# Two blocks of attention and MLP on one image per core: the products around the first transposes, whose results nobody reads

## The diff under test

The numbers of the first norm become 0 and 0: TensorE makes no product ahead of the first four transposes (3 before) and none behind them (2 before). The other three norms keep theirs.

```diff
-BUSY = ((3, 2), (6, 0), (5, 0), (6, 0))
+BUSY = ((0, 0), (6, 0), (5, 0), (6, 0))
```

## The program it belongs to

```python
# block 0: windows of 14 x 14 (padded), 12 heads of 16
xn = _layer_norm(x, norm1_w, norm1_b)
qkv = win(xn).reshape(Bn, N, D) @ qkv_w + qkv_b
attn = softmax(einsum(q * scale, k) + rel_h + rel_w)
x = shortcut + einsum(attn, v) @ proj_w + proj_b
x = x + gelu(_layer_norm(x) @ fc1_w + fc1_b) @ fc2_w + fc2_b
# block 1: one window of 16 x 16, 12 heads of 48, the same steps with tanh gelu
```

## Where the time went without the edit

| | |
|---|---|
| median of 3 runs | 139.77 us (139.37 to 140.02) |
| the profiled execution | 140.06 us, span of its slowest core 138.2 us |
| spans of cores 0 to 3, granted clock | 127.6 to 128.6 us, 1.00 |
| spans of cores 4 to 7, granted clock | 137.0 to 138.2 us, 0.83 |
| TensorE busy, of the span | 124.3 us, 90% |
| VectorE, ScalarE, GpSimd busy | 60%, 57%, 47% |

### Profiler output for the unedited kernel

One profiled execution on the slowest core, in us unless ns is written; L12 is line 12 of the kernel. 1 busy time (PEld: TensorE's weight loads), 2 busy tenths in 40 slices (PEclk: granted clock), 3 DMA queues, 4 the chain that ended last, 5 costly groups with the idle time before them and its releaser, 6 DMA issues.

```text
span 138.2 us, 2488 instructions; the slowest of 8 cores (127.6 to 138.2 us)
## 1 busy us (share of the span) xinstructions
PE 124.3 (90%) x903; PEld 103.8 (75%) x903; DVE 83.5 (60%) x213; ACT 78.8 (57%) x202; POOL 65.0 (47%) x89
## 2 busy tenths in 40 slices
PE   0688699989979889899999999999999999899992
PEld 0558698878657648669996998988868876496991
DVE  4469966687756734389657474697667554266002
ACT  3669769878873866059911668659675160004700
POOL 8303489357573383049943399404673283005000
PEclk9999988888888875888888888888888888888888
DMA  4799999892000000000000000000000000000001
GB/s 106 132 323 328 315 349 354 165 230 84 9 0 0 0 5 0 0 0 0 5 0 0 0 0 0 5 2 0 2 5 0 0 0 0 5 0 0 0 0 57
DMA packets 2732, 8.57 MB, mean 62 GB/s; under 512 B 288, under 2 KB 1184, under 8 KB 2720
## 3 DMA queue, kind: packets, MB, share of 16 engines
q1 hardware_dynamic: 2720, 8.42, 21.1%
HBM read 8.22 MB, written 0.20 MB: 61 GB/s over the span
## 4 chain that ended last, share of the span: by engine, by line
PE 79%; DVE 7%; ACT 4%; issue 3%; POOL 3%; DMA 2%; SPq 0%; DVEq 0%; ACTq 0%
PE bank L363 18%; PE bank L280 10%; PE bank L615 7%; PE bank L395 7%; PE bank L519 6%; PE bank L940 5%; PE bank L929 5%; PE bank L915 4%; PE bank L749 4%; PE bank L922 3%; POOL probs L507 3%; DVE w0qk_low L1184 2%; PE bank L766 2%; DMA pack<-in_pack 2%; PE bank L722 2%
## 5 line engine op out<-in xcount | busy, mean ns | idle before, releaser
L507 POOL TENSOR_TENSOR probs<-probs,rsum 112x448 f32<-112x448 f32 (+2 forms) x30 | 25.1, 846 | 26.5 <-DVE rsum L946 14.9
L466 ACT ACTIVATE probs<-bank,nmax 112x224 f32<-112x224 f32 (+1 forms) x48 | 21.5, 467 | 5.1 <-DVE nmax L453 5.1
L453 DVE TENSOR_REDUCE nmax<-bank 112x2 f32<-112x448 f32 (+2 forms) x30 | 17.0, 603 | 7.1 <-PE bank L922 4.2
L280 PE MATMUL bank<-pack 128*128 128x256 f32 x52 | 16.6, 478 | 4.5 <-DMA pack<-in_pack 4.5
L280 PEld LDWEIGHTS bank<-pack 128*128 128x128 f32 x52 | 12.3, 244 | 6.4 <-DMA pack<-in_pack 4.5
L234 POOL TENSOR_TENSOR lnrs<-lnve,mhalf 128x1 f32<-128x1 f32 x8 | 4.7, 594 | 17.4 <-DVE lnve L229 17.4
L648 DVE TENSOR_TENSOR rel<-bank,rel_part 64x384 fp32r<-64x384 f32 x16 | 8.9, 555 | 6.4 <-ACT rel_part L641 6.2
L487 ACT COPY PT<-bank 112x448 f32<-112x448 f32 (+1 forms) x10 | 5.5, 554 | 12.0 <-PE bank L749 6.4
L641 ACT ACTIVATE rel_part<-bank,pack 64x384 fp32r<-64x384 f32 x16 | 10.0, 622 | 4.0 <-PE bank L615 3.4
L487 DVE COPY PT<-bank 128x512 f32<-128x512 f32 (+1 forms) x14 | 9.0, 658 | 5.2 <-PE bank L749 4.9
L295 ACT CAST xnH<-bank 128x256 fp32r<-128x256 f32 x6 | 1.9, 375 | 17.9 <-PE bank L288 17.9
(11 more groups left out here) (170 smaller groups left out, 339.0 us busy)
## 6 DMA issues: line engine op xcount, KB each, us to landing
fc<-in_fc SPq DMA_DIRECT2D x2, 768.0 KB, 14.5
fc<-in_fc SPq DMA_DIRECT2D x2, 576.0 KB, 18.3
wk<-in_wk SPq DMA_DIRECT2D x1, 768.0 KB, 12.8
wq<-in_wq SPq DMA_DIRECT2D x1, 768.0 KB, 14.1
hot_whole<-in_hot SPq DMA_DIRECT2D x1, 672.0 KB, 8.7
wqkv<-in_wqkv SPq DMA_DIRECT2D x1, 576.0 KB, 7.3
wv<-in_wv SPq DMA_DIRECT2D x1, 576.0 KB, 14.8
wo<-in_wo SPq DMA_DIRECT2D x1, 576.0 KB, 18.3
```

Source lines behind the costliest of these rows:

```text
L280: nc.tensor.matmul(to[:, 0:T], ident, pack[:, 0:T], start=True, stop=True)
L453: nc.vector.tensor_reduce(nmax[0:view.shape[0], u % RING, 0:view.shape[1]], view, AX.X, ALU.max, negate=True)\
L466: nc.scalar.activation(probs[u % PROBS][0:rows, t, 0:cols], view[:, t, :], ACT.Exp, bias=nmax[0:rows, u % RING, t:t + 1], accum_out=esum[0 ...
L507: nc.gpsimd.tensor_tensor(view, view, scale.broadcast_to(list(view.shape)), ALU.mult).then_inc(self.scaled, 1)
```

## On the chip

Faster: a run takes 6.4% less time than it did.

The changed kernel took 130.89 us (median of 4 runs, 130.60 to 131.22), the kernel before 139.9 us in the same measurement (4 runs, 139.37 to 140.25): a ratio of 0.936, interval 0.932 to 0.940. The forecast was 140.5 us, slower.

The account below looks back on a forecast made before the run. The prediction took the weight load, then VectorE's splits, to bound the front. Half-speed loss less slack gave 0.5 to 1.3 us, less 0.1, about +0.75 us on 139.77: 140.5 us, range 139.5 to 141.3.

Parts of the forecast that it names:

- the base: Whole kernel: the 139.77 us of the kernel before, to which the prediction added about +0.75 us.
- the 0.81 clock of four cores: Slow cores' granted clock falls to 0.81 at about 15 us; with 10 fewer early passes perhaps some 3 us later.
- the rivals: Strongest: the clock falls 3 us later, gives back 0.6 us, warm-up hides in slack: 139.2 us; over 0.5% faster: 0.10.
- The start at half speed: 30 query products: without fills they start at 1.2 GHz, stay there 3.4 to 5 us, lose 1.7 to 2.5 us.
- the slack: Gap on TensorE between last query product and first key product: 1.2 us, leaving 0.5 to 1.3 us of delay.
- Earlier transposes: Front: transposes start a few tenths earlier without three products ahead; weight load, then VectorE bound, so 0.1 us gain at most.

## Afterwards

### Why the forecast missed, and what of it held

**The main cause of the measured gain is a clock, not the change's work.** In the measurement of the result, cores 4 to 7 ran the kernel before at a mean clock of 0.83 and took 137.9 us, while cores 0 to 3 took 128.1 at full clock in the same execution; the changed kernel had all eight cores at 1.0 and took 128.6 on cores 4 to 7 (medians of the four cores). The other executions agree by their times, 139.4 to 140.3 us (4) against 130.6 to 131.2 (4). TensorE works for 90% of the span; from 60 to 100 us a slowed core had 292 of its records, a core at full clock in the same execution 330. In rounds in which the kernel before kept its clock, it took 130.3 to 130.45 us. Why cores 4 to 7 lost the clock is not shown.

**The step that failed: the base.** The prediction added its terms to 139.77 us. It took the 0.81 clock of four cores as a property of the code that the changed kernel would share, and allowed only that it might come 3 us later, worth 0.6 us. The case that came, all eight cores of the changed kernel at the full clock, was neither in the range nor among the rivals. The profile of the kernel before had the number for it: its own cores 0 to 3 say that it takes 127.6 to 128.6 us on a core when the clock holds; with the 1.9 us between the slowest core's span (138.2) and the measured time (140.06) that makes 130.5 us, and in three later sets the kernel before measured 130.31, 130.36 and 130.45. The forecast should have had two centres, one for each clock.

**Does the change keep the clock up? Not shown.** For it stands that in the measurement of the result 4 of 4 executions of the kernel before took over 139 us and 4 of 4 of the changed kernel under 132. Against it stands that in three later sets the kernel before, unchanged, took 129.96 to 132.28 us in all of 65 executions. So the fills, on real data or on zeros, do not by themselves bring the lower clock about. Those sets ran on three different chips; on which chip the first measurement ran is not on record, so the chip itself is a rival that no run excludes. A variant with only the two products behind the transposes met it once in eight executions, on cores 0 to 3 (136.98 us). The lasting lower clock of the kernel before was not met again, so whether the change helps under the conditions in which it appears stays open. The Trainium skill, in TensorE: Matmul & The Clock Gate, under Seeing it yourself in Part 1, has a limit on peak current that takes a whole die to 13/16 of the clock once a third core on it runs dense products. The trace of the kernel before agrees in the level, 0.81, and in that all four cores of one half fall together; the 65 later executions, with the same products on all eight cores, do not agree that it must come, and the measurement decides.

**The start at half speed: right, with an extent that was set too narrow.** The prediction said that without the fills the query products begin at 1.2 GHz, lose 1.7 to 2.5 us, get 1.2 us back from the slack ahead of the keys, and cost about 0.75 us. Where no core had a lasting lower clock, the changed kernel took 131.26 us against 130.36 for the kernel before (ratio 1.008, 1.006 to 1.010) and, in another set, 131.19 against 130.45 (1.005, 1.002 to 1.009): 0.9 and 0.74 us. From the first query product to the first product of the positions, the kernel with the same fills on zeros took 7.4 us on six cores and 7.6 to 7.7 on two; the changed kernel beside it took 7.6 to 8.6 us by core. The prediction let the half speed last 3.4 to 5 us. No row of the kernel before shows the 3.4; in three profiled executions of the changed kernel the stretch lasted 2.7 to 5.9 us by core, 4.7 in the mean. On the slowest core of the one that took 131.16 us it lasted from 10.95 to 16.66 us, 5.7 us, and that core needed 8.6 us to the positions where the kernel with fills needs 7.4: 1.2 us lost behind the slack. Small differences in the mean clock are not the reason: on cores 4 to 7 of that set, whose clock was 1.000 in the mean with the change and 0.998 without, the slowest of the four took 129.1 us with it and 128.4 without, in the mean of the executions. The slack is shown by itself: three more products in that gap, 1.2 us of TensorE, left the kernel before at 130.61 against 130.31 us (ratio 1.001, 0.998 to 1.004). The Trainium skill, in TensorE: Matmul & The Clock Gate, under What's actually happening, puts the cost of the slow start at under 1% of a typical kernel; 0.5 and 0.8% here agree.

**Earlier transposes: more than the 0.1 us allowed.** The prediction held that the load of the weights and VectorE set when the query products start, so that the removed products ahead of the transposes gain next to nothing. With the change the first query product came at 10.52 us in the mean of the cores, against 10.89 with fills on zeros in the same rounds: 0.37 us earlier. Over all kernels profiled, that mean is 10.50 to 10.68 us in the five executions without the three products ahead and 10.80 to 11.13 in the six with them. Where `pack` lands late, the three products push the transposes, and VectorE's work behind them, back: on one core they ran from 5.36 to 8.28 us, and VectorE finished the first split of the weights only at 11.7. The earlier start takes back part of what the half speed costs: the mean span over the cores grows by 0.6 and 0.4 us in the two sets. The slowest core, which sets the time, loses 0.7 to 0.9, as the half-speed stretch ends at another moment on every core.

**That the fills matter by the clock and not by their work: shown.** With the same five fills on a tile of zeros the kernel took 1.001, 1.000 and 1.001 of the kernel before in three sets. The three fills ahead of the transposes alone gave 1.007 (1.004 to 1.010), as bad as none: on four cores the query products began at the 2.4 GHz level and lost it within 0.4 to 1.5 us, on the other four they were at half speed from the first (one of them after 3.42 us idle, three after 2.64). The two behind the transposes alone gave 1.003 (1.000 to 1.005), with the full speed held on one core of eight. With both, the kernel before held it on all eight cores; on zeros 21 of 24 cores in three executions did, and the other three ran their first products at half speed until 14.0 to 14.3 us. They had been idle for 1.77 to 2.06 us before them.

### What to carry to other kernels

Before adding terms to a measured time, look at the span and the clock of every core: where four cores say 128 us and four say 138, a change can be "worth" 7% by which clock the run gets, and the comparison has to be repeated in rounds with the clock known. In this kernel fill products kept TensorE at full speed on nearly all cores only where they stood both ahead of the transposes and behind them, up to 0.9 to 2.1 us before the work that needs it: on 37 of the 40 cores profiled so. How much they are worth is the half-speed loss less the slack behind the first stage, here 0.7 to 0.9 us of 130.

### What the runs showed of the hardware

- With the three fills ahead of the transposes alone, seven cores stood idle for about 2.64 us, and four of them then began their products at full speed; it fell to half only 0.4 to 1.5 us into that work (on core 0 full from 10.92 us, half from 12.0). In the kernel before, with 0.93 to 1.78 us idle ahead of them, all eight cores kept the full speed.
- The granted clock of the profile does not show the half speed at the start: it stands at 1.00 from 11 to 13 us on core 6 of the changed kernel, where the 9 records of 2 us stand 0.21 us apart; it does show the fall on core 0 of the kernel with three fills, 0.51. The distance between products tells both.
- A lower clock can last for an execution or for a few us. On core 1 of the changed kernel, in the execution that took 131.16 us, it stood at 0.81 from 68 to 72 us and at 1.00 from 72 to 74, with TensorE busy for 1.66 to 2.00 us of every two:

```profile
68.00:70.00 2.00, 1.99 (x9) 1.38 (x8) 2.00 (x10) 0.00 (x0) 1.56 (x3) 0.81 0.00 0
...
72.00:74.00 2.00, 2.00 (x20) 2.00 (x19) 0.48 (x2) 0.99 (x3) 0.00 (x0) 1.00 0.00 0
```

  In most later executions of the kernel before, cores 0 to 3 stood at 0.98 to 0.995 in the mean, with spans of about 128 us as at 1.00. One execution of the kernel before with three more fills between queries and keys had cores 4 to 7 at 0.93 to 0.96 and took 133.2 us.
